# Hand-placed activation table loads, and a shorter end, in a six-block network on 8 cores

## The diff under test

Loads are written by hand, and the build then adds none of its own. Three sets are used: one with silu, one with gelu, one with both exponential and logarithm. At the end, x + 0.5 y is formed ahead of the last product, and the product is added to x straight from PSUM. Each sequence has its own output DMA, issued in the last block of the local layers. `copy_G` and `top_tanh` change places in one spot.

```diff
+SILU_SET, EXP_SET, GELU_SET = "silu_and_others", "natural_log_exp_and_others", "gelu_and_others"
@@ opening_stage, ACT @@
+            nc.scalar.preload_act_table_set(SILU_SET)
             m.copy_hT(act, 0, 0)
...
             m.silu_gate(act, 0, 1, 3)
+            nc.scalar.preload_act_table_set(EXP_SET)
             a.exp_q(act, 0, 0)
...
             a.copy_vT(act, LAYERS - 1, 1)
+            nc.scalar.preload_act_table_set(SILU_SET)
+            a.copy_G(act, LAYERS - 1, 1)
             m.top_tanh(act, 1, 0)
-            a.copy_G(act, LAYERS - 1, 1)
...
+            nc.scalar.preload_act_table_set(EXP_SET)
             for n in REST:
                 follow.act(act, n)
@@ state_space @@
+    AFTER_FRONT = (GELU_SET, EXP_SET)
@@ act_front @@
         if n == 9:
+            nc.scalar.preload_act_table_set(SILU_SET)
             act.wait_ge(z_in_psum, t + 1)
...
             nc.scalar.activation(u_act[:, u], ..., ACT.Silu).then_inc(u_ready, 1)
+            nc.scalar.preload_act_table_set(AFTER_FRONT[t])
@@ local_attention @@
+    def halve(dve, s):
+        dve.wait_ge(bias_added, unit(LAYERS - 1, s) + 1)
+        nc.vector.scalar_tensor_tensor(x[:, rows_of(s), :], y[:, rows_of(s), :], 0.5, x[:, rows_of(s), :],
+                                       ALU.mult, ALU.add).then_inc(x_halved, 1)
+
     def finish(dve, s):
-        dve.wait_ge(y_for_attn, SEQS * LAYERS + s + 1)
-        nc.vector.scalar_tensor_tensor(x[:, rows_of(s), :], y[:, rows_of(s), :], 0.5, x[:, rows_of(s), :],
-                                       ALU.mult, ALU.add).then_inc(x_done, 1)
-        settle(dve, x_done, s + 1)
+        dve.wait_ge(x_halved, s + 1)
+        dve.wait_ge(ffn_in_psum, unit(LAYERS - 1, s) + 1)
+        nc.vector.scalar_tensor_tensor(x[:, rows_of(s), :], f_half(s, 0, 1).rearrange("p (j f) -> p j f", f=DIM), 0.5,
+                                       x[:, rows_of(s), :], ALU.mult, ALU.add).then_inc(x_done, 1)
+
+    def store(sp, s):
+        sp.wait_ge(x_done, s + 1)
+        sp.dma_start(k.dram["out"][:, rows_of(s), :], x[:, rows_of(s), :]).then_inc(k.stored, 16)
@@ run, SP @@
+                if not follow:
+                    @block.sync
+                    def _(sp):
+                        for s in range(SEQS):
+                            store(sp, s)
+                        sp.wait_ge(k.stored, 16 * SEQS)
@@ run, DVE, for each s @@
-                        add_ffn(dve, l, s)
+                        if more:
+                            add_ffn(dve, l, s)
...
                         if not more:
+                            halve(dve, s)
                             finish(dve, s)
@@ run, ACT @@
                         exponential(act, l, 1, 3)
+                        nc.scalar.preload_act_table_set(GELU_SET)
                         copy_prob_T(act, l, 1, 0)
                         gate(act, l, 0, 0)
...
                         gate(act, l, 1, 2)
...
                         if not more and follow:
+                            nc.scalar.preload_act_table_set(EXP_SET)
                             follow.act(act, 12)
                         if more:
                             copy_qkT(act, l + 1, 0, 0, QUERIES)
                             copy_qkT(act, l + 1, 0, 1, QUERIES)
+                            nc.scalar.preload_act_table_set(EXP_SET)
@@ build @@
         local.run(follow=None)
-        store_stage(k)
```

More of the change, by code:

```diff
@@ L1612, in sem @@
         return k.sem(f"loc_{n}")
-    edge_zero, x_done = sem("edge_zero"), sem("x_done")
+    edge_zero, x_halved, x_done = sem("edge_zero"), sem("x_halved"), sem("x_done")
     y_for_attn, y_for_ffn = sem("y_for_attn"), sem("y_for_ffn")
@@ L2228, in _ @@
                         hidden(dve, l, 0, 2)
-                        add_ffn(dve, l, 0)
                         if more:
+                            add_ffn(dve, l, 0)
                             rotate(dve, l + 1, 0, 0, KEYS)
                         if not more:
+                            halve(dve, 0)
                             finish(dve, 0)
                         if not more and follow:
+                            settle(dve, x_done, 1)
                             follow.dve(dve, 2)
@@ L2266, in _ @@
                         hidden(dve, l, 1, 2)
-                        add_ffn(dve, l, 1)
+                        if more:
+                            add_ffn(dve, l, 1)
                         if not more:
+                            halve(dve, 1)
                             finish(dve, 1)
@@ L2380, in local_attention @@
     return steps
[L2383 to L2391, removed]
 def build(nc, dram, shapes):
```

## The computation

```python
x = x + 0.5 * moe(norm(x))                # 8 experts, silu gate
x = x + linear_attention(norm(x))         # 6 layers, softmax of q and of k
x = x + 0.5 * moe(norm(x))
x = x + 0.5 * local_ffn(norm(x))          # 2 layers: attention in windows of 64, then a gelu FFN
x = x + ssm(norm(x))                      # conv, silu, softplus(dt), scan over 16 states
x = x + 0.5 * local_ffn(norm(x))          # the same 2 layers, same weights
# softplus(v) = relu(v) + log(1 + exp(-|v|))
# ffn of a local layer: h = a * gelu(g); y = y + h @ w2 + b2
```

## Baseline

| what | before |
|---|---|
| time, median of 3 runs | 491.1 us (490.28 to 491.86) |
| the profiled execution: its time; span of its slowest core | 491.9 us; 490.0 us |
| spans of the 8 cores | 483.5 to 490.0 us |
| busy: PE / DVE / ACT / POOL | 79% / 67% / 52% / 39% |
| table loads | 20, each 1.283 us |
| of these, ahead of gelu (L1955) | 5 |
| ahead of the local layers' exp (L1937) | 2 |
| ahead of silu (L455, L1389) | 2 and 2 |
| in softplus: exp (L1406), log (L1408) | 1 and 2 |
| ahead of the scan's exp (L1421) | 3 |
| others (L438, L638, L1478) | 1 each |
| output DMA | 1 of 256 KB, 2.1 us from issue to landing |

### One profiled run, no edit

The page is one execution under the profiler, slowest core; times in us unless marked ns, Lnnn a source line. Parts: engine busy times, 40 slices in busy tenths (PEclk is TensorE's granted clock), DMA queues, the critical chain, the costliest instruction groups (busy, mean ns, idle before and its releaser), DMA issues. The chain is left out here.

```text
span 490.0 us, 8070 instructions; the slowest of 8 cores (483.5 to 490.0 us)
## 1 busy us (share of the span) xinstructions
PE 389.0 (79%) x2840; PEld 297.8 (61%) x2840; DVE 330.4 (67%) x825; ACT 253.5 (52%) x729; POOL 190.5 (39%) x176
## 2 busy tenths in 40 slices
PE   5888888888888887778767478898878789686895
PEld 5657777655754675546665466676664467454684
DVE  2476676674949558595644389799976874859633
ACT  1343434442367483593836657865615766367551
POOL 1034343301707409164010266497972812818101
PEclk9998999999889999999889599999998999999989
DMA  8930000000000000000000000000000000000000
GB/s 232 350 106 1 1 2 0 2 1 1 0 2 0 2 1 0 1 2 2 0 1 0 1 2 1 1 0 1 1 2 2 0 1 2 0 1 1 1 1 21
DMA packets 1047, 9.15 MB, mean 19 GB/s; under 512 B 112, under 2 KB 112, under 8 KB 752
## 3 DMA queue, kind: packets, MB, share of 16 engines
q1 hardware_dynamic: 1008, 8.65, 5.7%
HBM read 8.39 MB, written 0.26 MB: 18 GB/s over the span
## 5 line engine op out<-in xcount | busy, mean ns | idle before, releaser
L1962 POOL TENSOR_TENSOR loc_qk_sb<-loc_qk_sb,loc_by_sin_sb 128x512 f32<-128x512 f32 x28 | 37.9, 1355 | 76.8 <-DVE loc_by_sin_sb L1814 76.8
L1974 POOL TENSOR_TENSOR loc_inv_norm_sb<-loc_ss_sb,neg_half_sb 128x8 f32<-128x8 f32 x32 | 55.5, 1742 | 15.6 <-DVE loc_ss_sb L1826 15.1
L1937 ACT ACTIVATE loc_prob_sb<-psum,loc_neg_top_sb 128x128 f32<-128x128 f32 x128 | 45.4, 385 | 19.5 <-DVE loc_neg_top_sb L1845 19.2
L186 PE MATMUL psum<-pack_first_sb 128*128 128x128 f32 x348 | 49.6, 300 | 5.8 <-DMA pack_first_sb<-pack_first 5.8
L186 PEld LDWEIGHTS psum<-pack_first_sb 128*128 128x128 f32 x348 | 47.5, 215 | 7.9 <-DMA pack_first_sb<-pack_first 5.8
L1463 POOL TENSOR_TENSOR ssm_read_sb<-ssm_state_sb,ssm_c_row_sb 128x512 f32<-128x512 f32 x32 | 41.0, 1286 | 24.2 <-DVE ssm_state_sb L1350 22.4
L1350 DVE TENSOR_TENSOR_SCAN ssm_state_sb<-ssm_decay_sb,psum 128x512 f32<-128x512 f32 x28 | 33.9, 1213 | 7.9 <-PE psum L1194 6.4
L1672 PE MATMUL psum<-pack_loc_sb,loc_hT_sb 128*128 128x512 f32 x64 | 33.7, 637 | 3.5 <-ACT loc_hT_sb L1910 3.5
L1835 DVE SCALAR_TENSOR_TENSOR loc_qk_sb<-loc_inv_norm_sb,loc_qk_sb 128x512 f32<-128x512 f32 x32 | 28.3, 903 | 9.5 <-POOL loc_inv_norm_sb L1974 9.5
L1230 PE MATMUL psum<-ssm_read_sb,pack_first_sb 128*128 128x256 f32 x128 | 33.0, 382 | 1.6 <-DVE ssm_gated_sb L1312 0.8
L1811 DVE TENSOR_TENSOR loc_qk_sb<-psum,rot_cos_sb 128x512 f32<-128x512 f32 x32 | 21.9, 684 | 14.1 <-PE psum L1672 14.1
(11 more groups left out here) (216 smaller groups left out, 947.8 us busy)
## 6 DMA issues: line engine op xcount, KB each, us to landing
pack_loc_sb<-pack_loc SPq DMA_DIRECT2D x1, 4232.0 KB, 27.4
pack_lin_sb<-pack_lin SPq DMA_DIRECT2D x1, 1926.0 KB, 13.2
pack_moe_sb<-pack_moe SPq DMA_DIRECT2D x1, 768.0 KB, 6.8
pack_ssm_sb<-pack_ssm SPq DMA_DIRECT2D x1, 679.0 KB, 28.6
pack_first_sb<-pack_first SPq DMA_DIRECT2D x1, 332.0 KB, 4.6
x_sb<-x SPq DMA_DIRECT2D x1, 256.0 KB, 3.4
out<-x_sb SPq DMA_DIRECT2D x1, 256.0 KB, 2.1
```

The source lines that it names most:

```text
L186: k.nc.tensor.matmul(out[:, 0:P], k.ident[:], k.ident[:], start=True, stop=True)
L1937: last = nc.scalar.activation(prob[:, a, cols], score_bank(a)[:, cols], ACT.Exp, bias=neg_top[:, a, g:g + 1], accum_out=total[:, a, g:g + 1])
L1962: nc.gpsimd.tensor_tensor(qk[:, j, half], qk[:, j, half], by_sin[:, j, half], ALU.add)\
L1974: nc.gpsimd.tensor_tensor(inv_norm[:, s, j, of(b)], ss[:, s, j, of(b)], k.neg_half[:, 0:HEADS], ALU.pow)\
```

## Timing with the edit

The kernel now needs 1.2% less time.

The change took the kernel from 490.73 us (490.28 to 491.86) to 484.68 us (483.63 to 485.78), medians of 4 runs each: ratio 0.9877, 95% interval 0.9857 to 0.9898, so 5.0 to 7.0 us less, 6.0 us by the medians. Now and then an execution of any of these kernels is some per cent slower, with the cores of one die at a lower clock, and all times here are of the others. The span of the slowest core in the profiled execution (485.29 us) went from 490.0 to 483.5 us.

A forecast was written before the change was run, and what follows sets the result against it. Chains passing from engine to engine bound the kernel, a table load costing 1.28 us only where unhidden and awaited. Terms summed to 9.0 us, cut to 8 us for other engines' chains: 483.1 us predicted, range 480.2 to 486.8 us.

The forecast's parts named there:

- three terms that were worth 3.6 us: Opening 1.1 us, the scan's first exp 1.2 us and the second softplus 1.3 us, all from table loads removed.
- other chains: Chains of other engines close behind would take back some of the 9.0 us sum, leaving 8 us expected.
- Loads between local layers: Between local layers, twice, the load ahead of exp moves into ACT's 3.17 us idle time: 2.3 us in all.
- First softplus: Loads ahead of exp and logarithm go, 2.57 us; a new load after the last gelu costs about 0.35 us.
- The scan's first exp: At the scan's start, the load ahead of its first exp goes; the scan waits for it: 1.2 us.
- Second softplus: Beside the scan, two loads go; DVE and POOL carry most of the time, so 1.3 of 2.57 us count.
- Opening: Loads ahead of each expert block's first silu lie beside the gate product; only part comes free: 1.1 us.
- Gelu loads: At the gelus, loads only change places with a copy that did not wait: 0 us.
- The end: One DVE operation of 0.46 us and a stage boundary leave the path, last DMA carries half the bytes: 0.9 us.
- The slower exp of the combined set: In local layers and scan, 0.05 us more per exp, 192 exps: 9.6 us, about 492.7 us; slower given 0.02.

## Looking back

### Why the prediction was right, and where its steps missed

The kernel was forecast at 483.1 us (480.2 to 486.8); it took 484.7 us. The way and the range held. Of the 9.0 us that the terms summed to, the traces show 5.3, and three terms that were worth 3.6 us gave nothing. The forecast took off 1 us for other chains without saying which. The main cause of the gain: table loads of 1.28 us left two chains on which somebody waited for ACT. The first softplus gave 2.2 us (with its loads as before, and the one ahead of the scan's first exp, the kernel took 487.17 us, 2.1 us more by the ratios); about half of this goes with a shorter stretch at half clock of TensorE, as told below. The two loads between local layers gave 1.8 us (with these two put back, the two stretches up to the last q copy of the layer grew from 24.54 and 25.99 us to 25.43 and 26.87 us, and the kernel by 2.1 us). The shorter sum and store at the end gave 1.4 us.

Point by point:

- **Loads between local layers, forecast 2.3 us: right.** ACT is idle for 3.2 us ahead of two copies out of PSUM; the load now lies in that time. Measured 1.8 us, somewhat less. A quarter of a us each is given back where ACT next waits for DVE's row maxima (0.72 us in place of 0.45 us), and 0.13 to 0.15 us more before the q copies of the second sequence.
- **First softplus, two loads less and one ahead of it, forecast 2.2 us: right on ACT, and right in the time partly by luck.** Its log came 2.17 us sooner after the last gelu (6.19 us before, 4.02 after), with the new load costing 0.39 us where 0.35 was forecast. The stretch up to the scan's 13th copy of C got 2.18 us shorter. But with this softplus and the scan's load as before, the scan's second step came only 1.1 us later on the 5 cores on which PE had 6.8 us of half clock, as in the changed kernel, and 2.4 us later on the 3 cores with 10.2 us, as in the kernel before. So about half of the gain at that step is a shorter stretch at half clock, which the forecast did not have. Why that stretch is shorter stays open: PE's idle time, 8.0 us, was the same on all these 8 cores.
- **The scan's first exp, forecast 1.2 us: this step failed.** It said that "the scan waits for it". The first step of the scan did, and came 3.4 us sooner in all. The second step waits for a product of PE, behind 2.34 us of filler matmuls (results not used) at half clock: it came 2.3 us sooner, and the 1.2 us were lost. With that load put back, together with the loads of the opening and of the second softplus (485.65 us in all, 0.2 us more by the ratios), the first step came 1.2 us later and the second at the same 14.2 us. The wait that counts was one step further on than the one that was read, and the trace of the kernel before had it: its first step waits 1.24 us for ACT, its second 2.00 us for PE. Taking the fillers away raised the gain at the second step only from 2.3 to 2.9 us; what holds the rest there, PE's half clock (all of that time without fillers) or its waits for copies, was not separated.
- **Second softplus, forecast 1.3 us of 2.57: this step failed.** It counted ACT's time as half on the path because DVE and POOL are busy there. The stretch took 12.83 us before and 12.81 us after. PE runs 13 filler matmuls there, 3.06 us in all, the next scan step stands behind them and DVE waits 3.2 us for it, and ACT's loads end within that wait. Shown by taking the fillers from both kernels: then the stretch is 13.05 us with the loads and 10.35 us without. They bridge the time of a softplus with its loads and were not shortened with it; the changed kernel without them took 481.94 us, 2.7 us less by the medians.
- **Opening, forecast 1.1 us: this step failed.** In the first expert block the load stood without idle time before it, from 15.32 to 16.60 us, and yet delayed nothing that counts: PE's product for the silu behind it ended at 16.55 us. Without the load ACT waits 1.28 us for PE at the same place. In the second block the same holds, and tanh, now behind a load and a copy, makes DVE wait 0.28 us; the stretch got 0.09 us longer. So a load with no idle time before it costs only what the work behind it would not have waited for anyway. The loads "lie beside the gate product" was seen; the end of the product was not compared with the end of the load.
- **Gelu loads, forecast 0: right.** They only change places with a copy, and the gelus come at the same time.
- **The end, forecast 0.9 us: right in kind, small in size.** It was 1.02 us: 0.38 us for the operation (from the last gelu to the last sum 2.25 us before and 1.87 after, where 0.46 was counted), 0.33 us for the boundary ahead of the DMA (0.36 to 0.03 us), and 0.32 us for the DMA of half the size (from its issue to the end of the span 2.41 and 2.09 us, by the lowest). The same operation left the path in the first pass too, where the next block's norm waits for x: 0.4 us that the prediction did not count. With the old end put back both came back.
- **The slower exp of the combined set, the way to the other side: it did not come.** A 128x128 exp of the local layers took 383 ns on the mean, 385 before, and an exp of the scan 500 ns, 503 before.

The Trainium skill says in "ScalarE: Activation LUTs", section "What ACT_TABLE_LOAD costs", that a load takes ~1283 ns and that a drain of ~1380 ns comes on top, 2.66 us for each switch. The trace agrees on the first number (1283 ns, all 35 loads of the two slowest cores' pages) and not on the second: in the kernel before, the load between layers began 0.02 us after the copy ahead of it, and exp 0.02 us after the load's end. An estimate by that page's 2.66 us makes the two loads between layers worth up to 5.3 us; 1.8 were measured. The same page says, in "Table sets: the hidden batching unit", that `natural_log_exp_and_others` holds exp and ln together; here the 20 loads became 15, and log follows exp in 0.66 us.

### What to carry to other kernels

A load, or any other instruction, costs what its consumer waits for it, so compare its end with the end of the other operand's producer, and do so for the next consumer as well, since the second step of a loop may wait for another engine. Filler matmuls that keep the clock up are sized to the wait that they bridge: whoever shortens that wait has to shorten them too, or they become the path (here 13 matmuls, 3.06 us in all, held 2.5 us back: the stretch took 12.81 us with them and 10.35 us without). Where an engine sits idle ahead of a chain, put its table load there and not at the first use. Where two kernels are compared, look at how long the clock was low in each before a gain is put down to the edit.

### What was not expected of the hardware

- TensorE's granted clock fell to half (1.2 GHz) at the hand-over from the local layers to the scan on every core, while PE sat idle through the softplus and the stage boundary, and stayed there when PE was busy again: 8.0 us of idle time and 10.2 us at half clock before; 5.8 us of idle time and 6.8 us at half clock after. The idle time alone does not set the length: with the first softplus as before, 8.0 us of idle time went with 6.8 us at half clock on 5 cores and with 10.2 us on 3. It was 17.1 us (before) and 13.7 us (after) without the fillers. The Trainium skill, "TensorE: Matmul & The Clock Gate", section "What's actually happening", says that an idle PE is clocked at 1.2 GHz and a busy one at 2.4 GHz; the trace shows these two levels, but each comes late: in the 7 us at the scan's start PE was busy for 5.52 us at a mean clock of 0.53, and in the 6 us ahead of it for 1.66 us at 0.98.
- The changed kernel without fillers is faster in spite of twice as long a half clock: 13.7 against 6.8 us. Here the place of the fillers cost more than the clock gave.
- Where else the clock falls differs from core to core and run to run (17.8 to 36.9 us at half clock in one execution, whose spans lie 5.9 us apart). Beside that, the 1 us of the new end did not show in the time of the kernel with the old one (ratio between 0.9831 and 0.9920) and was plain in the rows.
